# A layernorm root by a power on GpSimd and one iteration step, in place of a seed on VectorE and three steps

### What does this kernel compute?

```python
def _layernorm(x, axis=-1, eps=1e-05):
    m = jnp.mean(x, axis=axis, keepdims=True)
    v = jnp.var(x, axis=axis, keepdims=True)
    return (x - m) / jnp.sqrt(v + eps)
...
    x = _layernorm(x + _L0_attn_ref(x, ...), axis=-1)
    x = _layernorm(x + _L0_ffn_ref(x, ...), axis=-1)
```

### What was edited?

Before, VectorE made a seed of 1/sqrt(v + eps) by an integer shift and subtraction on the bits of v + eps, and GpSimd refined it by three steps of y = y (1.5 - v y y / 2). After, VectorE only writes v + eps (`ve`) and half of it (`vh`); GpSimd takes v + eps to the power of -0.5 and refines it by one such step. What follows, shift, squares and norms, is as before.

```diff
+        cm = sb("cm", [P, TB])
+        ve = sb("ve", [P, TB])
...
-                v.tensor_scalar(vh[:, :], mv[:, :, 1], EPS, None, ALU.add).then_inc(s["seed_done"], 1)
-                dve.wait_ge(s["seed_done"], 4 * (t - 1) + 1)
-                v.tensor_scalar(ya[:, :].bitcast(I32), vh[:, :].bitcast(I32), 1, None, ALU.arith_shift_right).then_inc(s["seed_done"], 1)
-                dve.wait_ge(s["seed_done"], 4 * (t - 1) + 2)
-                v.tensor_scalar(y0[:, :].bitcast(I32), ya[:, :].bitcast(I32), -1, MAGIC, ALU.mult, ALU.add).then_inc(s["seed_done"], 1)
-                v.tensor_scalar(vh[:, :], vh[:, :], 0.5, None, ALU.mult).then_inc(s["seed_done"], 1)
+                v.tensor_scalar(ve[:, :], mv[:, :, 1], EPS, None, ALU.add).then_inc(s["seed_done"], 1)
+                v.tensor_scalar(vh[:, :], mv[:, :, 1], EPS, 0.5, ALU.add, ALU.mult).then_inc(s["seed_done"], 1)
...
+            v.memset(cm[:, :], -0.5)
...
-                    pool.wait_ge(s["seed_done"], 4 * t)
-                    for n in range(3):
-                        v.tensor_tensor(ya[:, :], y0[:, :], y0[:, :], ALU.mult).then_inc(s["newton"], 1)
-                        pool.wait_ge(s["newton"], 15 * (t - 1) + 4 * n + 1)
-                        v.tensor_tensor(yb[:, :], ya[:, :], vh[:, :], ALU.mult).then_inc(s["newton"], 1)
-                        pool.wait_ge(s["newton"], 15 * (t - 1) + 4 * n + 2)
-                        v.tensor_tensor(yb[:, :], c15[:, :], yb[:, :], ALU.subtract).then_inc(s["newton"], 1)
-                        pool.wait_ge(s["newton"], 15 * (t - 1) + 4 * n + 3)
-                        ins = v.tensor_tensor(y0[:, :], y0[:, :], yb[:, :], ALU.mult).then_inc(s["newton"], 1)
-                        pool.wait_ge(s["newton"], 15 * (t - 1) + 4 * n + 4)
+                    pool.wait_ge(s["seed_done"], 2 * t)
+                    v.tensor_tensor(y0[:, :], ve[:, :], cm[:, :], ALU.pow).then_inc(s["newton"], 1)
+                    pool.wait_ge(s["newton"], 8 * (t - 1) + 1)
+                    v.tensor_tensor(ya[:, :], y0[:, :], y0[:, :], ALU.mult).then_inc(s["newton"], 1)
+                    pool.wait_ge(s["newton"], 8 * (t - 1) + 2)
+                    v.tensor_tensor(yb[:, :], ya[:, :], vh[:, :], ALU.mult).then_inc(s["newton"], 1)
+                    pool.wait_ge(s["newton"], 8 * (t - 1) + 3)
+                    v.tensor_tensor(yb[:, :], c15[:, :], yb[:, :], ALU.subtract).then_inc(s["newton"], 1)
+                    pool.wait_ge(s["newton"], 8 * (t - 1) + 4)
+                    v.tensor_tensor(y0[:, :], y0[:, :], yb[:, :], ALU.mult).then_inc(s["newton"], 1)
+                    pool.wait_ge(s["newton"], 8 * (t - 1) + 5)
```

More of the change, by code:

```diff
@@ L769, in step @@
                 if Y:
-                    pool.wait_ge(s["seed_done"], 4 * t)
-                    for n in range(3):
-                        v.tensor_tensor(ya[:, :], y0[:, :], y0[:, :], ALU.mult).then_inc(s["newton"], 1)
-                        pool.wait_ge(s["newton"], 15 * (t - 1) + 4 * n + 1)
-                        v.tensor_tensor(yb[:, :], ya[:, :], vh[:, :], ALU.mult).then_inc(s["newton"], 1)
-                        pool.wait_ge(s["newton"], 15 * (t - 1) + 4 * n + 2)
-                        v.tensor_tensor(yb[:, :], c15[:, :], yb[:, :], ALU.subtract).then_inc(s["newton"], 1)
-                        pool.wait_ge(s["newton"], 15 * (t - 1) + 4 * n + 3)
-                        ins = v.tensor_tensor(y0[:, :], y0[:, :], yb[:, :], ALU.mult).then_inc(s["newton"], 1)
-                        pool.wait_ge(s["newton"], 15 * (t - 1) + 4 * n + 4)
+                    pool.wait_ge(s["seed_done"], 2 * t)
[9 more added lines that the diff above has]
+                    pool.wait_ge(s["newton"], 8 * (t - 1) + 5)
                     v.tensor_tensor(ya[:, :], mv[:, :, 0], y0[:, :], ALU.mult).then_inc(s["newton"], 1)
-                    pool.wait_ge(s["newton"], 15 * (t - 1) + 13)
+                    pool.wait_ge(s["newton"], 8 * (t - 1) + 6)
                     v.tensor_tensor(nmr[:, :], c0[:, :], ya[:, :], ALU.subtract).then_inc(s["rstd_done"], 1)
@@ L786, in step @@
                     v.tensor_tensor(yb[:, :], mv[:, :, 1], c128[:, :], ALU.mult).then_inc(s["newton"], 1)
-                    pool.wait_ge(s["newton"], 15 * t)
+                    pool.wait_ge(s["newton"], 8 * t)
                     v.tensor_tensor(sq[:, bass.ds((t - 1) * TB, TB)], ya[:, :], yb[:, :], ALU.mult).then_inc(s["sq_done"], 1)
```

### Where does the old version spend its time?

One profiled execution on the slowest core, in us unless ns is written; L12 is line 12 of the kernel. 1 busy time (PEld: TensorE's weight loads), 2 busy tenths in 40 slices (PEclk: granted clock), 3 DMA queues, 4 the chain that ended last, 5 costly groups with the idle time before them and its releaser, 6 DMA issues.

```text
span 626.8 us, 13674 instructions
## 1 busy us (share of the span) xinstructions
PE 526.9 (84%) x3849; PEld 494.6 (79%) x3849; DVE 487.8 (78%) x1316; ACT 356.1 (57%) x751; POOL 302.1 (48%) x480
## 2 busy tenths in 40 slices
PE   3778999999999523077999999999999999999971
PEld 2777888888897411065999999999999999999971
DVE  3668887887888256992777888889898989899983
ACT  3466788879878322023555555565647574756651
POOL 0223655654744143005444444466777676544644
PEclk9879999999999755558999999999999999999995
DMA  8142145135222210021000000011111111000000
GB/s 227 46 123 57 38 121 157 56 100 156 76 81 68 67 33 2 6 18 27 21 19 19 20 19 20 16 32 36 36 33 36 32 36 36 27 19 14 33 25 33
DMA packets 49866, 31.68 MB, mean 51 GB/s; under 512 B 14112, under 2 KB 47472, under 8 KB 49808
## 3 DMA queue, kind: packets, MB, share of 16 engines
q1 hardware_dynamic: 44864, 21.39, 12.9%
q0 software_dynamic: 4224, 8.75, 5.1%
q10 hardware_dynamic: 720, 0.82, 0.4%
HBM read 22.25 MB, written 8.69 MB: 49 GB/s over the span
## 4 chain that ended last, share of the span: by engine, by line
PE 42%; issue 9%; DVE 6%; POOL 1%; ACT 1%; DMA 1%; DVEq 0%; POOLq 0%
PE ps L1216 20%; PE ps L1234 11%; PE ps L1224 7%; PE ps L1235 4%; DVE xs L1406 3%; PE ps L1247 1%; DVE h L1389 1%; ACT hh L1310 1%; ACT xs L1276 0%; DVE mv L1346 0%; DVE maskT L929 0%; DMA xs<-rows_dram,idx 0%; DVE bn L1338 0%; POOL out_dram L1183 0%; DMA bias_parts<-blo 0%
## 5 line engine op out<-in xcount | busy, mean ns | idle before, releaser
L1216 PE MATMUL ps<-wts,xh 128*128 x624 | 154.9, 332 | 0.8 <-issue 0.7
L1234 PE MATMUL ps<-wts,hh 114*128 (+1 forms) x468 | 119.2, 340 | 4.1 <-DVE xs L1406 3.5
L1406 DVE SCALAR_TENSOR_TENSOR xs<-ps,xs 128x128 f32 x312 | 108.3, 347 | 17.6 <-DVE xs L1406 11.9
L1194 POOL TENSOR_TENSOR xl<-xT,xh 127x128 fp32r<-127x128 f32 x156 | 68.4, 458 | 106.2 <-ACT xh L1291 100.9
L1216 PEld LDWEIGHTS ps<-wts,xh 128*128 128x128 f32 x624 | 106.4, 193 | 1.3 <-issue 1.3
L1235 PE MATMUL ps<-wts,hl 114*128 (+1 forms) x468 | 104.7, 224 | 0.0
L1216 PE MATMUL ps<-wts,xl 128*128 x312 | 100.3, 321 | 0.0
L1302 ACT ACTIVATE sg<-ps 128x684 f32<-128x684 f32 x78 | 57.9, 743 | 73.8 <-PE ps L1216 73.8
L1310 ACT ACTIVATE hh<-ps 114x768 fp32r<-114x768 f32 x78 | 63.3, 812 | 57.6 <-PE ps L1224 56.0
L1234 PEld LDWEIGHTS ps<-wts,hh 114*128 114x128 f32 (+1 forms) x468 | 88.8, 190 | 7.9 <-issue 7.6
L1235 PEld LDWEIGHTS ps<-wts,hl 114*128 114x128 f32 (+1 forms) x468 | 90.3, 193 | 0.0
(11 more groups left out here) (230 smaller groups left out, 978.2 us busy)
## 6 DMA issues: line engine op xcount, KB each, us to landing
xt<-_attn_hidden_states_dram SPq DMA_DIRECT2D x8, 512.0 KB, 4.9
xres<-_attn_hidden_states_dram SPq DMA_DIRECT2D x8, 512.0 KB, 4.6
rows_dram<-x1s SPq DMA_DIRECT2D x8, 512.0 KB, 3.4
st<-in_L_ffn_W_dram SPq DMA_DIRECT2D x16, 171.0 KB
st<-in_L_ffn_Wg_dram SPq DMA_DIRECT2D x8, 171.0 KB
stl<-in_L_ffn_Wg_dram SPq DMA_DIRECT2D x8, 171.0 KB
stl<-in_L_ffn_W_dram SPq DMA_DIRECT2D x8, 171.0 KB
xs<-rows_dram,idx POOLq DMA_INDIRECT x64
```

The source lines that it names most:

```text
L1194: v.tensor_tensor(xl[0:D - 1, i % 2, u, :], xT[0:D - 1, bass.ds(off[u], P)], xh[0:D - 1, i % 2, u, :].bitcast(F32), ALU.subtract).then_inc ...
L1216: mm = pe.matmul(ps[:, 2 * w + u, 0:HF], a[:, t % 2, u, :], wflat[:, bass.ds(w1[u] + (b + w * HF), HF)], start=(k == 0), stop=(k == 2))
L1234: pe.matmul(ps[:, 6 + u, 0:2 * D], hh[0:n, t % 2, u, k, :], w2flat[0:n, bass.ds(at, 2 * D)], start=(k == 0), stop=False)
L1406: v.scalar_tensor_tensor(out=row, in0=ps[:, 6 + u, k * D:(k + 1) * D], scalar=xsflat[:, bass.ds(off[2 + u], 1)], in1=row, op0=ALU.mult, op ...
```

### How long did it take before?

| | before |
|---|---|
| median of 3 runs | 630.18 us (628.68 to 630.98) |
| profiled execution, its own time | 628.64 us |
| its span in the profile | 626.8 us |
| granted TensorE clock, mean | 0.928 |
| busy: TensorE | 526.9 us, 84% |
| busy: VectorE | 487.8 us, 78% |
| busy: ScalarE | 356.1 us, 57% |
| busy: GpSimd | 302.1 us, 48% |
| idle of ScalarE ahead of x1s (L540), released by GpSimd's `nmr` (L783) | 29.5 us over 8 times |
| first instruction of phase 2 | at 237.67 us |

### What was expected?

GpSimd's dependent chain ahead of ScalarE's x1s was taken as the bound; 5.4 us from six steady steps plus 1.7 and 3.1 from the last two make 10.2, taken as 9, giving 621 us, range 617 to 628.

### What happened to the run time?

The kernel now needs 1.7% less time.

The changed kernel takes 619.72 us in the median of 4 runs (619.37 to 620.08), the kernel before 630.57 us in 4 (628.68 to 630.98): 10.85 us less, a ratio of 0.9834 with a 95% interval of 0.9812 to 0.9855. The profiled execution took 620.08 us and spans 618.2 us, 8.6 us less than the one of before.

What follows compares the result with a forecast made beforehand.

Steps and rivals of the forecast that it cites:

- the shift near 138.9 us, so ScalarE's 2.05 us wait vanishes or nearly so: Steady step, GpSimd's chain ahead of x1s: shift ready near 138.9 us, ScalarE's 2.05 us wait gone or nearly so.
- the power takes 1.0 us, as five passes of 0.20: GpSimd's new power instruction in each step: estimated at 1.0 us, as five passes of 0.20 us.
- The chain to x1s was to lose 1.7 and 3.1 us: Last two steps, where nothing covers GpSimd's chain: 1.7 us and 3.1 us saved, seed included.
- six steady steps give about 0.9 us each, 5.4 us: Loop over steps in the first phase: six steady steps each about 0.9 us shorter, 5.4 us together.
- only where VectorE waits for ScalarE's exponential, 0.94 us: Steady step: the loop gets shorter only where VectorE waits for ScalarE's exponential, 0.94 us.
- a power costs some 6 us: GpSimd's power costs some 6 us a step, element by element; kernel about 640 us; slower by over 0.5%: 0.08.
- A later wait that catches some of the gain: After the earlier start of the second phase: a later wait may catch some, so 9 us taken of 10.2.

### Why was the prediction right?

The prediction was 621 us, range 617 to 628, faster with a chance of 0.80; measured were 619.72 us. Its mechanism held in the main; the price of the power and the sum of the steady steps were mis-sized, with effects in opposite directions, and what stops the gain in a steady step was only in part what it said. In what follows `bn_aggr` is VectorE's instruction that makes mean and variance ready, and steps 8 and 9 are the last two of phase 1; the six before step 8 are the steady ones.

**The main cause.** GpSimd's dependent chain between the variance and the shift decides when ScalarE can write x1s, and x1s lies on the loop from step to step. In a steady step the change made the way from `bn_aggr` to x1s 1.79 us shorter (7.86 to 6.07), and the step 0.94 us (22.98 to 22.04). Kernels with other chains put the step in the same order: 8.76 us (power and three steps) gave 23.89, 7.86 (before) gave 22.98, 6.47 (power and one step, old seed chain on VectorE too) gave 22.44, 6.07 (the change) gave 22.04, 5.84 (old seed, one step, no power) gave 21.82. That the operations became fewer on GpSimd is not the point: with the power and all three steps the kernel took 639.2 us, slower than before. Nor is VectorE's smaller work: with its old four-instruction chain put back alone, the kernel still took 621.2 us. That chain stands ahead of GpSimd's, and its 0.41 us brought 0.40 us a step back.

**Step "the shift near 138.9 us, so ScalarE's 2.05 us wait vanishes or nearly so": held.** The shift was ready 5.87 us after `bn_aggr`, which in the times of the old step is 138.99 us; the wait fell to 0.25 us. It held although the power took longer than forecast, for the reason in the next paragraph; that the two offset each other so closely was luck.

**Step "the power takes 1.0 us, as five passes of 0.20": the mis-sized term.** It took 1.64 or 1.65 us in six of its eight runs, 1.82 in the first and 1.83 in the last. In the steady steps this was hidden: while the power ran, fewer small instructions fell under VectorE's convolution, where each takes 0.6 us in place of 0.2 (four where it had been six). In steps 8 and 9 it shows. The chain to x1s was to lose 1.7 and 3.1 us; it lost 0.92 (5.28 to 4.36) and 2.62 us (7.80 to 5.18). Putting the change into the last batch alone gave the same 2.62 us.

**Step "six steady steps give about 0.9 us each, 5.4 us": right in size, too low in sum.** Five of the six gave 0.94 to 0.95 us, the first one 1.77 us, 6.50 us together; there ScalarE had waited 2.71 us, more than the 2.05 us from which the sum was made. Together with 0.68 us of step 8 and 2.63 us of the end the traces show 9.81 us, where the prediction's sum was 10.2 and it took 9. So the steady steps gave 1.1 us more than their term and the last two 1.5 us less than theirs (3.31 against 4.8), and the near agreement of the sums is luck. The medians differ by 10.85 us; what the other 1.0 us is, the two traces do not show.

**The reason given for 0.9, "only where VectorE waits for ScalarE's exponential, 0.94 us": half right.** That wait did vanish, and lengthening the chain by 0.90 us lengthened the step by 0.91 us over the same wait. But the loop did not end where the wait ended. Since x1s is earlier, ScalarE's copy of the expert weights is earlier, and GpSimd's subtraction of 128 x 684 values, which follows it, now begins ahead of a tap (a multiply-add) of VectorE's convolution and holds it up: the tap takes 1.23 us in place of 0.64 and ends 0.45 us behind the subtraction (142.97 and 143.42 us). With VectorE's old seed chain put back it is 0.45 us too (142.11 and 142.56), with the old seed and one step, without the power, 0.46 (120.46 and 120.92), though x1s starts 6.47 and 5.84 us behind `bn_aggr` there. In all three the `mx` behind that tap, VectorE's maximum over the second half of the scores, starts 6.48 us behind x1s. So a second loop, over x1s, the copy, the subtraction and the tap, took over from the exponential, and handed on 0.40 of the old seed's 0.41 us. Cutting the two subtractions of a step down to 8 of 684 and 24 of 384 columns brought another 0.22 us a step in the changed kernel and nothing in the kernel before (22.98 and 23.00). Without them the same change is worth 1.18 us a step (23.00 to 21.82), more than the wait of 0.94 us; that the gain came out at just 0.94 us is luck.

One more tap is held in the changed kernel: the first one over `YI`, under GpSimd's subtraction `st` - `stl`, takes 1.71 us in place of 0.44. It costs nothing there, since VectorE still waits 0.20 us for TensorE ahead of the first `mx`.

The Trainium skill, page "SBUF — State Buffer", section "Terms", says that VectorE and GpSimd arbitrate for a shared port pair, that it is held for a whole instruction, and that the loser blocks fully instead of sharing the bandwidth. The three pairs of ends above agree: the tap overlaps the subtraction by 0.78, 1.07 and 0.54 us, and ends 0.45 to 0.46 us behind it whatever the overlap. The Trainium skill's page "GPSIMD Engine Reference", section "Specifications", names VectorE instructions with two SBUF inputs as such a case, and the tap is one (XF and YI).

Of the 0.85 us that came back behind x1s, 0.22 are this collision. The other 0.63 are argued to be slack that was there before the change. The changed kernel without the subtractions and the kernel with the old seed, one step and no power both stop at 21.82 us, from two different sides. In both VectorE waits for TensorE ahead of the first `mx` (0.16 and 0.94 us), from `mx` to `mx` it takes the 2.25 us that TensorE allows (2.24 and 2.26), and from VectorE's copy for the projections (`XL`) to the first `mx` it takes 10.46 us before and after the change. The limit at which they stop looks like TensorE's own work. One steady step, from `XL` to `XL`, of the kernel before and of the changed kernel without the subtractions (length, then busy us of TensorE, its weight loads, VectorE, ScalarE and GpSimd, granted clock, DMA share and GB/s):

```profile
109.73:132.72 22.99, 21.83 (x167) 19.58 (x166) 18.97 (x55) 19.11 (x37) 12.97 (x22) 1.00 0.37 107
106.68:128.49 21.81, 21.66 (x167) 19.58 (x166) 19.68 (x53) 19.10 (x37) 9.37 (x15) 1.00 0.38 112
```

TensorE is idle for 1.16 us in the former and for 0.15 in the latter, in the changed kernel for 0.37, and with the old seed, one step and no power for 0.14; no other engine is busy for more than 20.2 us in any of them. This is read from the traces, in which the ends of TensorE's instructions are modelled; no run shortens TensorE's work to show it.

**The other side, "a power costs some 6 us": no.** It would have needed more than three times the 1.64 us measured.

**A later wait that catches some of the gain: none in phase 2** (389.13 and 389.01 us). Within step 8 a little was lost, 0.24 us: from x1s to `bn_aggr` 12.16 us became 12.40, in a stretch in which TensorE's granted clock is low in both kernels. With the old seed, one step and no power it was 11.22 us, with the clock at its upper level.

### What carries over to other kernels?

Read a chain of tiny dependent instructions by its start-to-start time, with the neighbour engine's load on top (0.28 us alone, 0.7 under VectorE's two-input work here), and compare a costlier instruction with that; a power of 1.64 us for 1,024 values costs as much as about six of them at 0.28 us. Shortening a loop is worth only what lies above the next loop: look for what the earlier result triggers (here a copy and a 1.64 us subtraction) and where that lands on another engine. Steps at the end of a pipeline, in which nothing covers the chain, pay nearly in full (here 3.31 us of the 3.54 by which their chains became shorter) and deserve a sum of their own.

### What did the runs show of the hardware that was not expected?

**TensorE's clock stayed up behind a shorter wait.** In step 8, the last but one of phase 1, TensorE has nothing to do until x1s comes. The timeline of the changed kernel there, TensorE alone, and its windows (length, busy us of TensorE, its weight loads, VectorE, ScalarE and GpSimd, then the granted clock, DMA share and GB/s):

```profile
203.74 1.09 PE L331 MATMUL ps<-cr,x1s 128*128 128x128 f32 x4 [3.90 <-ACT x1s L542]
204.62 1.92 PE L426 MATMUL ps<-cr,VT 128*128 128x128 f32 x8
```

```profile
202.30:204.30 2.00, 0.56 (x3) 0.59 (x4) 0.00 (x0) 1.19 (x4) 0.00 (x0) 0.60 0.00 0
204.30:206.30 2.00, 2.00 (x11) 2.00 (x10) 0.00 (x0) 1.18 (x2) 0.00 (x0) 0.50 1.01 279
```

The same with the old seed, one step and no power:

```profile
204.23 0.63 PE L329 MATMUL ps<-cr,x1s 128*128 128x128 f32 x4 [2.59 <-ACT x1s L540]
204.69 1.04 PE L424 MATMUL ps<-cr,VT 128*128 128x128 f32 x8
```

```profile
202.79:204.79 2.00, 0.56 (x5) 0.59 (x6) 0.00 (x0) 1.18 (x4) 0.00 (x0) 1.00 0.00 0
204.79:206.79 2.00, 2.00 (x15) 1.61 (x14) 0.00 (x0) 1.90 (x4) 0.00 (x0) 1.00 0.99 278
```

After 3.90 us of idle time TensorE ran at the lower of its two levels (0.50, 1.2 GHz), and eight transposes took 1.92 us; after 2.59 us it kept the upper one (1.00, 2.4 GHz), and they took 1.04. From x1s to `bn_aggr` that made 11.22 us in place of 12.40. This would account for the 1 us by which that kernel's median was below its expectation, but the trace is of one execution, the slowest of its four (618.03 us), and what the clock did in the others is not shown. In the other six profiles the clock fell as well, behind 3.88 to 6.24 us of idle TensorE; the one profile without a fall is also the one with the shortest idle stretch, and no run changed that stretch alone. How long the clock stays low varies, between about 3.4 and 7 us: with VectorE's old seed chain put back, and the power kept, it came back after some 3.4 us, where the changed kernel took 6.7, and the stretch took 11.03 us.

**The clock also fell without an idle engine.** In one steady step of the kernel with the old seed, one step and no power, windows as above:

```profile
142.00:144.00 2.00, 2.00 (x11) 2.00 (x11) 1.07 (x2) 0.48 (x1) 1.58 (x2) 0.50 1.02 282
```

TensorE is busy all through, in the twelve us ahead of this window too, and the granted clock is 0.50; that step took 24.73 us in place of 21.82. The kernel with the change for the last batch alone has one such step as well, 24.73 us in place of 22.99; the other six profiles have none. No run here tells the cause.
